# One-hot rows of the graph stage: made per batch of eight pieces by one VectorE instruction, not per piece by VectorE and ScalarE in turn

## The edit

row16 becomes one tile of two buffers with the eight pieces of a batch each. At the head of a batch VectorE copies the source numbers of the eight pieces to f16 (src16), and, after the bucket copy and the `hot` instruction, makes all eight one-hot rows of 128 by one comparison of two broadcast operands. The per-piece instructions of VectorE and ScalarE's instruction for the odd groups are gone; ScalarE still makes `row` in fp32. TensorE waits for row16 once per batch.

```diff
--- before.py
+++ after.py
@@ -537,7 +537,8 @@
         adj = ph.sb("adj", [P, BUCKETS * ACOLS], U16)
         far = ph.sb("far", [P, 2, 2, P])
         row = ph.sb("row", [P, RING, 2, P])
-        row16 = ph.sb("row16", [P, RING, 2, P], F16)
+        row16 = ph.sb("row16", [P, 2, CH, P], F16)
+        src16 = ph.sb("src16", [P, 2, CH], F16)
         number16 = ph.sb("number16", [P, ACOLS], F16)
         cols = ph.sb("cols", [P, RING, 2, ACOLS], F16)
         hot = ph.sb("hot", [P, 2, CH, 16], F16)
@@ -546,7 +547,7 @@
         psA = [ph.ps(f"psA{u}", [P, ACOLS]) for u in range(RING)]
         psB = [ph.ps(f"psB{u}", [P, D]) for u in range(2)]
         names = ("rec_in0 rec_in1 bias_zero adj_zero numbered hot_ready bucket_ready far_ready row_ready "
-                 "row16_even row16_odd cols_ready bias_ready g_done adj_added sums_out bias_added adj_out "
+                 "src16_ready row16_ready cols_ready bias_ready g_done adj_added sums_out bias_added adj_out "
                  "weights_in passed passed_dve").split()
         S = type("Sems", (), dict(zip(names, ph.sems(*names))))
         rec_in = (S.rec_in0, S.rec_in1)
@@ -633,9 +634,6 @@
                                    bias=rec[:, u, c + i, 8:9]).then_inc(S.far_ready, 1)
                 act.wait_ge(S.far_ready, g * 2 + 2 + BASE)
                 act.wait_ge(S.g_done, group_done(g - RING) + BASE)
-                if k % 2:
-                    act.activation(row16[:, k % RING], far[:, k % 2], ACT.Relu, scale=-1.0, bias=1.0
-                                   ).then_inc(S.row16_odd, 2)
                 act.activation(row[:, k % RING], far[:, k % 2], ACT.Relu, scale=-1.0, bias=1.0).then_inc(S.row_ready, 1)
 
             def out(g, k):
@@ -659,16 +657,18 @@
                 if k % BATCH == 0:
                     dve.wait_ge(S.bias_added, group_done(g - BATCH - 1) + BASE)
 
+                    dve.tensor_copy(src16[:, u], rec[:, u, :, 8]).then_inc(S.src16_ready, BATCH)
                     dve.tensor_copy(bucket[:, u], G.edge_bucket[0:1, bass.ds(g, BATCH)]).then_inc(S.bucket_ready, BATCH)
                     dve.tensor_tensor(hot[:, u], rec[:, u, :, 10:11].to_broadcast([P, CH, 16]),
                                       number16[:, 0:16].unsqueeze(1).to_broadcast([P, CH, 16]),
                                       ALU.is_equal).then_inc(S.hot_ready, BATCH)
+                    gate(dve, S.src16_ready, g + BATCH, S.passed_dve)
+                    dve.tensor_tensor(row16[:, u], src16[:, u].unsqueeze(2).to_broadcast([P, CH, P]),
+                                      number16[:, 0:P].unsqueeze(1).to_broadcast([P, CH, P]),
+                                      ALU.is_equal).then_inc(S.row16_ready, BATCH)
                 for i in range(2):
                     dve.tensor_scalar(cols[:, n, i], number16[:, :], rec[:, u, c + i, 9:10], None,
                                       ALU.is_equal).then_inc(S.cols_ready, 1)
-                    if k % 2 == 0:
-                        dve.tensor_scalar(row16[:, n, i], number16[:, 0:P], rec[:, u, c + i, 8:9], None,
-                                          ALU.is_equal).then_inc(S.row16_even, 1)
 
             def add(g, k):
                 if k % BATCH == 0:
@@ -691,10 +691,11 @@
                 n = k % RING
                 pe.wait_ge(S.cols_ready, g * 2 + 2 + BASE)
 
-                pe.wait_ge(*((S.row16_odd, g + 1 + BASE) if k % 2 else (S.row16_even, g + 2 + BASE)))
+                if k % BATCH == 0:
+                    pe.wait_ge(S.row16_ready, g + BATCH + BASE)
                 pe.wait_ge(S.adj_added, group_done(g - RING) + BASE)
                 for i in range(2):
-                    pe.matmul(psA[n][:, :], row16[:, n, i], cols[:, n, i], start=(i == 0), stop=(i == 1))
+                    pe.matmul(psA[n][:, :], row16[:, k // BATCH, 2 * (k % BATCH) + i], cols[:, n, i], start=(i == 0), stop=(i == 1))
                 pe.wait_ge(S.sums_out, reuse(g) + BASE)
                 pe.wait_ge(S.row_ready, done(g) + BASE)
                 pe.wait_ge(S.bias_ready, g + 1 + BASE)
```

## The computation

```python
    # first layer: one bias per head and edge, scattered into the graph's attention matrix
    eb = edge_attr @ We + be
    b_idx = edge_index[0] // n
    loc_src = edge_index[0] % n
    loc_dst = edge_index[1] % n
    attn = attn.at[b_idx, loc_src, loc_dst].add(eb)
    attn = jax.nn.softmax(attn, axis=2)
...
    # second layer: mean over the neighbours
    src, dst = (edge_index[0], edge_index[1])
    msgs = x[src]
    summed = jax.ops.segment_sum(msgs, dst, num_segments=x.shape[0])
    deg = jax.ops.segment_sum(jnp.ones_like(dst, dtype=x.dtype), dst, num_segments=x.shape[0])
    neighbor_mean = summed / jnp.maximum(deg, 1.0)[:, None]
```

## Where the time went without the edit

| What | Value |
|---|---|
| Median of 3 runs | 3083.93 us (3077.01 to 3084.45) |
| Profiled execution, its own time | 3073.25 us |
| Its span | 3071.5 us |
| Granted TensorE clock, mean of the span | 0.893 |
| Busy over the span | TensorE 77%, VectorE 57%, ScalarE 35%, GpSimd 31% |
| First and last TensorE instruction of the graph stage | 574.0 and 900.9 us |

### Profiler output for the unedited kernel

The page is one execution under the profiler, slowest core; times in us unless marked ns, Lnnn a source line. Parts: engine busy times, 40 slices in busy tenths (PEclk is TensorE's granted clock), DMA queues, the critical chain, the costliest instruction groups (busy, mean ns, idle before and its releaser), DMA issues. The chain is left out here.

```text
span 3071.5 us, 45340 instructions
## 1 busy us (share of the span) xinstructions
PE 2352.1 (77%) x13624; PEld 1922.6 (63%) x13624; DVE 1757.6 (57%) x3035; ACT 1066.6 (35%) x2313; POOL 962.0 (31%) x1184
## 2 busy tenths in 40 slices
PE   3079788577648971999999966799898896953886
PEld 2069667455437871889998825688797575633772
DVE  7954354799976641666666553277322484222675
ACT  0021211487853311666665502211222221112560
POOL 1277775566643004111111040000000062014444
PEclk9999899888988965999999957899799897986995
DMA  7031234200022304322325141011110111014545
GB/s 273 5 120 49 90 135 150 94 8 7 7 114 84 111 1 185 112 74 87 118 68 178 35 117 62 34 48 48 65 35 1 56 35 35 0 38 147 182 146 185
DMA packets 98807, 256.47 MB, mean 84 GB/s; under 512 B 35840, under 2 KB 40704, under 8 KB 96144
## 3 DMA queue, kind: packets, MB, share of 16 engines
q1 hardware_dynamic: 58928, 153.74, 13.8%
q0 software_dynamic: 33152, 77.25, 7.8%
q10 hardware_dynamic: 6624, 24.12, 2.6%
HBM read 233.66 MB, written 100.01 MB: 109 GB/s over the span
## 5 line engine op out<-in xcount | busy, mean ns | idle before, releaser
L2713 POOL DMA_INDIRECT rec_dram<-rec,rec_place x256 | 274.8, 1074 | 86.2 <-issue 79.6
L697 PE MATMUL graph_psA<-graph_cols,graph_row 128*128 128x512 f16 x384 | 132.2, 430 | 127.0 <-DVE graph_row L670 103.2
L1622 PE MATMUL expertsA__psH<-expertsA__xh,expertsA__w1h 128*128 128x256 f32 x736 | 208.5, 283 | 9.5 <-DVE expertsA__w1l L1568 7.1
L1622 PE MATMUL expertsA__psH<-expertsA__xl,expertsA__w1h 128*128 128x256 f32 x736 | 208.1, 283 | 0.0
L1622 PE MATMUL expertsA__psH<-expertsA__xh,expertsA__w1l 128*128 128x256 f32 x736 | 208.0, 283 | 0.0
L667 DVE TENSOR_SCALAR graph_cols<-graph_number,graph_rec 128x512 f16<-128x512 f16 x384 | 178.6, 485 | 0.0
L702 PEld LDWEIGHTS graph_psB<-graph_bias,graph_row 128*128 128x128 f32 x768 | 133.4, 218 | 36.1 <-issue 11.4
L1634 PE MATMUL expertsA__psY<-expertsA__w2h,expertsA__hh 128*128 128x512 f32 x368 | 147.8, 402 | 5.9 <-issue 5.9
L1634 PE MATMUL expertsA__psY<-expertsA__w2h,expertsA__hl 128*128 128x512 f32 x368 | 147.4, 400 | 0.0
L1622 PEld LDWEIGHTS expertsA__psH<-expertsA__xh,expertsA__w1h 128*128 128x128 f32 x736 | 140.4, 191 | 11.1 <-issue 7.3
L606 POOL TENSOR_TENSOR graph_bias<-graph_hot,graph_rec 128x256 f32<-128x256 f16 x192 | 123.2, 642 | 75.2 <-PE graph_psB L702 39.3
(11 more groups left out here) (599 smaller groups left out, 7032.1 us busy)
## 6 DMA issues: line engine op xcount, KB each, us to landing
xs_dram<-sort_zero SPq DMA_DIRECT2D x23, 512.0 KB
expertsA__xs<-xs_dram ACTq DMA_DIRECT2D x23, 512.0 KB, 4.2
ys_dram<-expertsA__y SPq DMA_DIRECT2D x23, 512.0 KB
expertsB__xs<-xs_dram ACTq DMA_DIRECT2D x23, 512.0 KB, 3.5
ys_dram<-expertsB__y SPq DMA_DIRECT2D x23, 512.0 KB
nmean_adj<-adj_dram SPq DMA_DIRECT2D x16, 512.0 KB, 3.6
av_dram<-aproj_av SPq DMA_DIRECT2D x8, 528.0 KB, 3.1
attn_v<-av_dram SPq DMA_DIRECT2D x8, 528.0 KB, 7.1
```

The costliest lines, as they stand in the source:

```text
L697: pe.matmul(psA[n][:, :], row16[:, n, i], cols[:, n, i], start=(i == 0), stop=(i == 1))
L1622: mm = pe.matmul(psH[(u * FC + f) % RING][:, 0:BLK], a[:, c, n], b[:, c], start=(c + k == 0), stop=(c == DC - 1 and k == 2))
L2713: pool.indirect_dma_start(out=G.rec_dram, out_offset=bass.IndirectOffsetOnAxis(ap=G.rec_place[:, j:j + 1], axis=0), in_=G.rec[:, j], in_of ...
```

## Forecast, written ahead of the run

The prediction took VectorE to bound the graph stage. Its net +0.3 to +0.4 us per batch, times 48, gave 14 to 19 us; with GpSimd contention of at most 10 us it took +20 us: 3104 us, range 3080 to 3122.

## Timing with the edit

Run time went up by 0.8%.

The changed kernel takes 3104.02 us (3097.21 to 3106.8, 6 runs), the kernel before, in the same comparison, 3079.29 us (3073.27 to 3084.45, 6 runs). The ratio is 1.008, with a 95% interval of 1.0062 to 1.0098: slower by 24.7 us (19 to 30 us by the interval).

The account below looks back on a forecast made before the run.

Parts of the forecast that it names:

- VectorE alone sets the stage, and ScalarE's relief is worth nothing: Graph stage: VectorE, busy 82.00 of 82.00 us, bounds it; the row16 instruction ScalarE gives up is worth nothing by itself.
- The price of the removed rows: Graph stage, VectorE: four row16 instructions of 0.302 us leave each batch, 0.23 us each after overlap, 0.93 us saved.
- The wide instruction at the same rate as an fp32 one of its size: Graph stage, VectorE: the added 128x1024 comparison runs at about one element per clock, adding 1.15 us net per batch.
- about 0.1 us for the copy: Graph stage, VectorE: the small copy of source numbers to f16 adds 0.08 to 0.15 us per batch.
- the way to the other side: Graph stage: f16 wide instruction at two elements per clock, about 0.68 us; kernel about 3073 us; faster by over 0.3%: 0.15.
- GpSimd would stretch the wide instruction by up to 0.2 us a batch: Graph stage: GpSimd's SBUF reads lengthen VectorE's wide instruction by 0.2 us per batch, 10 us in all at most.
- The sum: Graph stage: VectorE's removed and added instructions net +0.3 to +0.4 us per batch, times 48: 14 to 19 us.

## Afterwards

### Why the time came as predicted, and which step of the prediction missed

**The main cause.** The graph stage is bound by VectorE, which was busy 82.00 of 82.00 us before and after the change. The change moves four of the eight 128-wide one-hot rows of a batch (four groups, eight pieces of the edges; 48 batches in the stage) from ScalarE, which had room, to VectorE, which had none. With that half given up alone and the rows made one by one, the stage grew by 46.3 us (325.4 to 371.7) and the kernel took 3123.03 us against 3075.19. Making the rows in one instruction is a gain, but a smaller one: with ScalarE's half kept and the even groups' rows batched, the stage shrank by 16.4 us and the kernel took 3056.82 us against 3075.19. The two add up to +29.9 us; the stage measured +29.3 us, the kernel +24.7 us. VectorE's own steps, each taken from its start to the start of the next, account for the whole of the stage's difference: the removed rows gave back 43.7 us, the wide instruction took 53.6 us, the copy of the source numbers 3.7 us, and the cols instructions, which make the 512-wide one-hot rows, eight a batch, and which the change doesn't touch, 15.7 us more than before. That is +29.3 us.

**That VectorE alone sets the stage, and ScalarE's relief is worth nothing: right.** ScalarE's busy time fell from 67.08 to 53.83 us in 82 and the stage got longer.

**The price of the removed rows, 0.93 us a batch from their mean duration less the overlap with the neighbour: right.** Without them the stage was 44.9 us shorter, 0.935 us a batch. It could have been feared that the stalls in that mean would only pass on to the cols instructions, which would have left 0.68 us; cols fell from 0.484 to 0.469 us instead, while the bucket copy, a small one at the head of a batch, rose from 0.150 to 0.266 us; the two nearly cancel. One reading under this price was slightly off: the 194.0 us that VectorE's groups add up to take 90.1 us for cols, in which the overlaps of one cols instruction with the next are already left out. By count and mean (193 x 0.486 us) the sum is 197.6 us, the overlap 0.078 us in place of 0.07, and the price 0.90 us a batch. Neither the forecast nor its sign hangs on it.

**The wide instruction at the same rate as an fp32 one of its size, which the prediction called one element per clock, about 1.15 us net, and about 0.1 us for the copy: right in the size.** It took 1.205 us and the copy 0.161 us. The reason was left open in the prediction, and a dense operand gives it: with two f16 operands that are both dense along the innermost step the same 1024 elements took 0.672 us, so it is the source number repeated along the innermost step that halves the rate. The even groups' four rows alone, 512 elements with the repeated operand, took 0.673 us, as long as the 1024 dense ones. The Trainium skill, "VectorE: DVE Perf Modes", section "What auto-detection actually checks", says that two elements per cycle are taken if every tensor is 16-bit with step plus or minus 1. The two durations, 0.672 us dense and 1.205 us repeated, agree. This was also the way to the other side that the prediction named, two elements per clock and a kernel faster by some 11 us: it did not happen, but with a dense operand it does. Its price was set too low: the dense operand brought the stage 17.0 us below the one before, and about 5 us of that are the cols instructions, at 0.471 us against 0.484.

**That GpSimd would stretch the wide instruction by up to 0.2 us a batch: this step missed.** The wide instruction was not stretched: its median was 1.206 us and 47 of the 48 took no more than 1.207 us. GpSimd was: its product, which makes the bias tile of a group, took 1.34 us beside the wide instruction, where the shortest took 0.61, and ran on past it, and the cols instructions, which no line of the change touches, rose from 0.484 to 0.527 us on average. That is 8 x 0.043 = 0.34 us a batch, 16.5 us over 48 batches by the means (15.7 us by the steps above).

The 0.2 us came from the mean, 1.438 us, of eight instructions of this shape in the attention stage. The trace of the kernel before shows what the mean hides:

```profile
L998 DVE TENSOR_TENSOR attn_mql<-attn_mq,attn_mqh x8: 1225/1227/2279, 934.2 to 1064.5; 128x1024 fp32r<-128x1024 f32 x8
...
932.05 5.52 POOL L988 TENSOR_TENSOR X<-X,attn_bsum 128x512 f32<-128x512 f32 x2
934.16 2.28 DVE L998 TENSOR_TENSOR attn_mql<-attn_mq,attn_mqh 128x1024 fp32r<-128x1024 f32 x1
...
946.73 1.87 DVE L998 TENSOR_TENSOR attn_mql<-attn_mq,attn_mqh 128x1024 fp32r<-128x1024 f32 x1 [0.40 <-ACT attn_mqh L1058]
```

Six of the eight took 1.23 us, with no GpSimd instruction beside them. The two long ones, 2.28 and 1.87 us, began while a GpSimd add was under way. In the graph stage the order is the other way round: GpSimd's product began during the wide instruction in every batch of the stage, 0.35 us behind its start, since it waits for `hot`, which VectorE makes right before the wide instruction, and it is the product that was held. In the one batch in which a GpSimd add was under way at the start, the wide instruction took 1.47 us:

```profile
579.05 0.59 POOL L619 TENSOR_TENSOR BIAS<-BIAS,graph_sums 128x128 f32 x1 [0.93 <-ACT graph_sums L642]
579.25 1.47 DVE L666 TENSOR_TENSOR graph_row<-graph_src,graph_number 128x1024 f16<-128x1024 f16 x1
```

That the cols instructions are long where they meet GpSimd is shown by cutting the product from 256 to 16 elements: the cols mean fell to 0.422 us, and the cols instruction right behind the wide one from 0.70 to 0.33 us, while the wide one stayed at 1.2 us. That they rose because the wide instruction is slow is shown by the dense operand, with which it took 0.672 us and the cols mean was 0.471 us. The overrun at the head of a batch is not the whole of it: with the dense operand too the product ended 0.48 us after the instruction and the first cols instruction behind took 0.70 us. The Trainium skill, "SBUF — State Buffer", section "Who interferes with whom", says that a VectorE instruction with two SBUF inputs contends with a GpSimd instruction that reads SBUF, that the port pair which the two engines share is an exclusive lock, and that the order of issue decides who is blocked. The trace agrees, in both orders: the wide instruction took 1.47 us where GpSimd was first and 1.2 us where it was first itself, and then the cut product, 0.26 us elsewhere, ended 0.08 us after it.

**The sum.** By the steps that held, a batch loses 0.93 us and gains about 1.15 and 0.09, which is +0.31; the cols stretch adds 0.34, together 0.65, against 0.61 measured in the stage. The prediction had +0.3 to +0.4, and 20 us with a part of the contention, which it put on the wrong instruction; measured were 24.7 us for the kernel. That its time of 3104 us agrees with 3104.02 to a tenth is partly luck: it counted from 3083.93 us, the median of the first three runs, and six runs of the kernel before gave 3079.29 us. The forecast loss was 4.7 us too small and its starting point 4.6 us too high.

**What stays open.** Why the slow wide instruction lengthens the later cols pairs of a batch, and not only the first, was not taken apart; that GpSimd comes later in the batch and so meets more of them is likely, but no run shows it. Nor was it taken apart why cols came only part of the way back (0.505 us) when the wide instruction was cut into two halves of 0.675 us at two places. Three kernels that wrote other values than the edges' (dense operand, no VectorE rows, cut product) gained 7 to 8 us more in the whole kernel than in the stage. In their traces 3.3 to 4.5 us of this lie in the first expert stage, but that stage was 3.2 and 3.4 us shorter in two kernels with the right values as well; the rest was not traced.

### What to carry to other kernels

When one engine is busy all through a stage, fewer and larger instructions there help, but work taken over from an engine with room costs its full price; split such a change, since here its two halves were worth -16 and +46 us. Price a two-input instruction by its operands: a 16-bit comparison whose one operand repeats along the innermost step ran at half the rate of the same one with dense operands. And add what it does to the neighbours: look at which of it and GpSimd's work begins first, and at the instructions behind it, since here instructions that nobody had edited took 0.34 us more a batch. And read a mean of few instructions together with its minimum, median and maximum: 1.438 us was six of 1.23 us and two long ones.

### What the runs showed that was not expected

- When a two-input VectorE instruction and an elementwise instruction of GpSimd met, the one that began second was long. The product of GpSimd took 1.34 us when it began inside the wide comparison, against 0.61 us at its shortest; the wide comparison took 1.47 us in the one batch in which a GpSimd add was there first, against 1.2 us in the others.
- The two cols instructions behind the wide one took 1.16 us, a pair that hardly met GpSimd 0.60 us.
- The damage grew faster than the instruction. At 0.672 us a batch (dense operand) or 0.673 us (even groups only) the cols mean was 0.471 and 0.473 us, lower than before the change (0.484); at 1.205 us it was 0.527 us. Twice 0.675 us, at two places, gave 0.505 us.
- The mean duration of a small instruction less its overlap with the neighbour (0.302 less 0.07 us) was its net price both ways, the changes of its neighbours included: 0.234 us each when four a batch were taken out, 0.241 us each when four were added.
